# Moving two layer norms into the last output projection, one residual split into the softmax, and giving the routed gate products a fourth bank

### What does this kernel compute?

```python
h = _layernorm(x) * (1 + ca) + sa
x = x + ga * attention(h)      # 16 heads of 128; indexer of 16 heads, top 64 of the causal keys, softmax, @ wo
h = _layernorm(x) * (1 + cb) + sb
x = x + gb * ffn(h)
# ffn: shared(h) * sigmoid(h @ sgate.T) + sum over the top 4 of 16 experts e of
#      coef_e * ((silu(h @ gate_e.T) * (h @ up_e.T)) @ down_e.T)
```

### What does the change do?

The sixth norm moves off the end of the choice of keys and out of heads 0 and 2. Its statistics and normalization follow VectorE's low output half of head 13, and its transposes stand after the first four heads of the last output projection. The seventh is loaded into the buffer that held the probabilities, once all their transposes have landed, and is transposed after the value product of head 15. In the last pipeline the low output half of head h-3 (`o_lo`) moves from after the softmax and the query split into the softmax, behind its first reduction. In the routed experts the first chunk of odd steps uses another bank, so that this chunk waits for the step before the previous one. Blank lines and unchanged code are left out:

```diff
         LNB1 = [PT, OB, PT, OB]
-        LNB5 = [LG[0], LG[1], LG[0], LG[1]]
-        BANKS = {1: LNB1, B + 1: LNB5}
+        BANKS = {1: LNB1}
         QLB = [LG[0], LG[1], SC[0], SC[1]]
...
-            return xt if m < LNS - 1 else xr
+            return xt if m < LNS - 2 else xr
...
                 for t in range(TT):
-                    W(sp, s["lnT_mm"], KT * m)
+                    if m < LNS - 2:
+                        W(sp, s["lnT_mm"], KT * m)
+                    else:
+                        for u in range(2):
+                            for part in (HI, LO):
+                                sp.wait_ge(landed[u][part], 8 * H)
                     if m < B:
...
                         src = x2_d[n]
-                    sp.dma_start(xt[:, t, :], src).then_inc(x_in[t], 16)
+                    sp.dma_start(ln_in(m)[:, t, :], src).then_inc(x_in[t], 16)
...
                                  transpose=True).then_inc(landed[u][part], 16)
-                if at(h, 2):
-                    load_x(B + 2)
...
                     last_heads(sp, last_transposes)
-                    load_gate_weights()
+                    load_x(LNS - 2)
                 for t in range(TT):
...
                     if b == B - 1:
-                        sp.wait_ge(s["lnT_mm"], KT * (LNS - 1))
+                        sp.wait_ge(s["lnT_mm"], KT * (LNS - 2))
                     sp.dma_start((xr if b < B - 1 else xt)[:, t, :], x[b, tok(t), :]).then_inc(xr_in[t], 16)
...
                     load_x(B + 1)
+                if b == B - 1:
+                    load_gate_weights()
                 for t in range(TT):
...
                                        scale=erecs[:, t:t + 1]).then_inc(s["ph_hi"], 1)
-                    if at(h, 0, 2):
-                        ln_affine(B + 1, (h,))
                     if not at(h, H - 2, H - 1):
...
                     last_heads(act, last_body)
+                    ln_sd(B + 1)
                     o_hi(H - 2, g - 1)
+                    ln_affine(B + 1)
+                    ln_sd(B + 2)
                 o_hi(H - 1, g)
...
                     kv_hi(ph + 1)
-                else:
-                    ln_sd(ph + 2)
-                    if do_idx:
-                        act.activation(warm[:], eps_t[:], ACT.Exp)
-                    else:
-                        router_hi()
-                        ln_affine(ph + 2)
+                elif not do_idx:
+                    ln_affine(B + 2)
+                    router_hi()
             for t in range(TT):
...
                     dve.wait_ge(s["x2_ok"], NT - TT + t + 1)
-                link(dve.bn_stats(st6[:, t, :], xt[:, t, :]))
+                link(dve.bn_stats(st6[:, t, :], (ln_in(m) if m < LNS - 1 else xt)[:, t, :]))
                 dve.bn_aggr(mv[:, t, :], st6[:, t, :]).then_inc(s["xn_stat"], 1)
...
                     link(dve.reciprocal(rs[:, t:t + 1], sd[:, t:t + 1]))
-                    dve.tensor_scalar(ln_in(m)[:, t, :], xt[:, t, :], mv[:, t, 0:1], rs[:, t:t + 1],
+                    if m == LNS - 1:
+                        dve.wait_ge(s["lnT_mm"], KT * m)
+                    dve.tensor_scalar(ln_in(m)[:, t, :], (ln_in(m) if m < LNS - 1 else xt)[:, t, :], mv[:, t, 0:1], rs[:, t:t + 1],
                                       ALU.subtract, ALU.mult).then_inc(s["xn_ok"], 1)
...
-                def softmax(h, bs=bs, closed=True, rec=rec):
+                def softmax(h, bs=bs, closed=True, rec=rec, o_lo=o_lo):
...
                                                  -SCALE, 3e38, ALU.add, ALU.min, nmx[:, t:t + 1]).then_inc(s["sm_ok"], 1)
+                        if bs == B - 1 and i == 0 and not at(h, 0, 1, 2):
+                            o_lo(h - 3, gs - 3)
                         if i >= 2:
...
-                def last_body(h, u, o_lo=o_lo, softmax=softmax):
+                def last_body(h, u, softmax=softmax):
                     gs = H * (B - 1) + h
...
                         last_q(h + 1, 1 - u)
-                    if not at(h, 0, 1, 2):
-                        o_lo(h - 3, gs - 3)
                     recips(h, B - 1)
...
                                                  op0=ALU.mult, op1=ALU.subtract).then_inc(s["ph_lo"], 1)
-                    if at(h, 0, 2):
-                        ln_lo(B + 1, (h, h + 1))
...
                     last_heads(dve, last_body)
-                    for h in range(H - 3, H):
-                        o_lo(h, H * bs + h)
-                if ph + 1 >= B and not do_idx:
-                    ln_norm(ph + 2)
+                    o_lo(H - 3, g - 2)
+                    ln_norm(B + 1)
+                    o_lo(H - 2, g - 1)
+                    for t in range(TT):
+                        ln_stats(B + 2, t)
+                    ln_lo(B + 1)
+                    ln_norm(B + 2, stats=False)
+                    o_lo(H - 1, g)
+                    ln_lo(B + 2)
                     router_lo()
...
                     topk(bi, lambda g=g, o_lo=o_lo: o_lo(H - 1, g), 2)
-                    if ph + 1 >= B:
-                        ln_norm(ph + 2)
                 if ph + 1 < B:
                     kv_lo(ph + 1)
-                elif not do_idx:
-                    ln_lo(ph + 2)
                 if do_idx:
...
                         ins = pe.transpose(LNB1[k][:, tok(t)], xt[:, t, tok(k)], ident[:])
-                    ins.then_inc(s["lnT_mm"], 1)
-
-            def ln_sixth(ks):
-
-                pe.wait_ge(s["xn_ok"], TT * (B + 2))
-                for k in ks:
-                    if k >= 2:
-                        pe.wait_ge(s["ln_aff"], KT * (B + 1) + k - 1)
-                    for t in range(TT):
-                        ins = pe.transpose(LNB5[k][:, tok(t)], xt[:, t, tok(k)], ident[:])
                     ins.then_inc(s["lnT_mm"], 1)
...
                               ).then_inc(s["score_mm"], 1)
-                    if at(h, 0, 2):
-                        ln_sixth((h, h + 1))
                     if not at(h, H - 2, H - 1):
...
                     out_head(0, True, False, range(3))
-                    with pe.Fori(1, H // 2) as h:
+                    with pe.Fori(1, H // 4) as h:
+                        out_head(h, False, False, range(3))
+                    ln_transpose(B + 1, B)
+                    with pe.Fori(H // 4, H // 2) as h:
                         out_head(h, False, False, range(3))
                     last_pv(H - 1, 1)
+                    ln_transpose(B + 2, B)
                     for h in range(H // 2, H - 1):
...
                         out_head(h, False, False, (3,))
-                    ln_transpose(ph + 2, ph)
...
         XB = [b[:].bitcast(F16) for b in bk[0:2]]
-        HB = [b[:].rearrange("p (m s) -> p m s", m=2) for b in bk[2:5]]
+        HB = [[b[:].rearrange("p (m s) -> p m s", m=2) for b in (bk[2] if u == 0 else bk[7], bk[3], bk[4])] for u in range(2)]
         RYB = bk[5:7]
...
                         act.wait_ge(s["hr_ok"], CT * i + c - 2)
-                    act.activation(rsg[0:m, c, 0:w], HB[c][0:m, 0, 0:w], ACT.Silu, scale=1.0 / (SX * SW)).then_inc(s["hr_silu"], 1)
+                    act.activation(rsg[0:m, c, 0:w], HB[u][c][0:m, 0, 0:w], ACT.Silu, scale=1.0 / (SX * SW)).then_inc(s["hr_silu"], 1)
                     act.wait_ge(s["hr_ok"], CT * i + c + 1)
...
                         dve.wait_ge(s["hr_lo"], CT * i + c - 2)
-                    dve.scalar_tensor_tensor(out=rhf[0:m, c, 0:w], in0=HB[c][0:m, 1, 0:w], scalar=SH / (SX * SW), in1=rsg[0:m, c, 0:w],
+                    dve.scalar_tensor_tensor(out=rhf[0:m, c, 0:w], in0=HB[u][c][0:m, 1, 0:w], scalar=SH / (SX * SW), in1=rsg[0:m, c, 0:w],
                                              op0=ALU.mult, op1=ALU.mult).then_inc(s["hr_ok"], 1)
...
                         turn(i + 1, 1 - u, (r + 1) % 3)
-                    if not at(i, 0):
+                    if ct == 0:
+                        if not at(i, 0, 1):
+                            pe.wait_ge(s["hr_ok"], CT * i - 5)
+                    elif not at(i, 0):
                         pe.wait_ge(s["hr_ok"], CT * i + ct - 2)
...
                             for a, c in PASSES:
-                                ins = pe.matmul(HB[ct][0:m, g, 0:w], wp13[:, u, a, a0:a0 + m], xT[:, u, c * KT + k, 0:w],
+                                ins = pe.matmul(HB[u][ct][0:m, g, 0:w], wp13[:, u, a, a0:a0 + m], xT[:, u, c * KT + k, 0:w],
                                                 start=(n == 0), stop=(n == 11))
```

### What did one profiled run look like?

The page is one execution under the profiler, slowest core; times in us unless marked ns, Lnnn a source line. Parts: engine busy times, 40 slices in busy tenths (PEclk is TensorE's granted clock), DMA queues, the critical chain, the costliest instruction groups (busy, mean ns, idle before and its releaser), DMA issues. The chain is left out here.

```text
span 1898.3 us, 40409 instructions
## 1 busy us (share of the span) xinstructions
PE 1799.6 (95%) x13328; PEld 1102.3 (58%) x13328; DVE 1396.4 (74%) x3026; ACT 1019.9 (54%) x2043; POOL 387.3 (20%) x610
## 2 busy tenths in 40 slices
PE   6987999999999999999898999999999999999998
PEld 3434555555554555545545444787878778784443
DVE  4878887877777787888746554677777777777986
ACT  4635766257660766548635333556656656654332
POOL 0000000000000000001100572333332333323750
PEclk8998999999999999999899999999999999999999
DMA  9941433133331323326512785688778788867984
GB/s 344 397 141 28 101 66 60 54 81 56 69 78 44 63 56 69 86 67 119 97 40 90 243 293 188 215 286 284 288 276 295 277 281 283 288 232 237 312 273 137
DMA packets 260621, 327.17 MB, mean 172 GB/s; under 512 B 177576, under 2 KB 179112, under 8 KB 253360
## 3 DMA queue, kind: packets, MB, share of 16 engines
q1 hardware_dynamic: 236464, 185.47, 34.1%
q0 software_dynamic: 24064, 140.52, 20.6%
HBM read 216.87 MB, written 67.13 MB: 150 GB/s over the span
## 5 line engine op out<-in xcount | busy, mean ns | idle before, releaser
L2101 PE MATMUL fb<-tiles,wp 128*128 128x256 f16 (+1 forms) x2304 | 226.3, 255 | 12.8 <-DVE rhf L1901 10.9
L1825 DVE SCALAR_TENSOR_TENSOR wp<-raw,wp 128x2816 f16<-128x2816 f32 (+1 forms) x91 | 201.9, 2219 | 43.5 <-ACT wp L1620 43.5
L455 POOL TENSOR_SCALAR erec<-erec 128x1 f32<-128x1 f32 x256 | 53.1, 207 | 884.0 <-DVE erec L895 883.5
L2036 PE MATMUL fb<-wide,wp 128*128 128x512 f16 x1032 | 229.8, 379 | 2.5 <-DVE wp L1825 2.5
L2101 PEld LDWEIGHTS fb<-tiles,wp 128*128 128x128 f16 x2304 | 192.1, 98 | 40.9 <-DVE rhf L1901 18.2
L617 ACT ACTIVATE probs<-probs,nmx 128x512 f32<-128x512 f32 (+3 forms) x256 | 140.6, 550 | 87.8 <-DVE nmx L911 87.6
L2036 PEld LDWEIGHTS fb<-wide,wp 128*128 128x128 f16 x1032 | 100.8, 98 | 124.2 <-DVE wp L1825 2.1
L1620 ACT ACTIVATE wp<-raw 128x2816 f16<-128x2816 f32 (+1 forms) x91 | 166.6, 1831 | 4.9 <-DMA raw<-in_w13s 4.8
L2117 PE MATMUL fb<-wp,rhp 128*128 128x512 f16 (+3 forms) x864 | 163.8, 343 | 0.4 <-DVE wp L1830 0.4
L1677 ACT ACTIVATE rhp<-rhf 128x256 f16<-128x256 f32 (+1 forms) x144 | 54.9, 381 | 193.3 <-DVE rhf L1901 190.2
L1830 DVE SCALAR_TENSOR_TENSOR wp<-raw,wp 128x1536 f16<-128x1536 f32 (+1 forms) x92 | 114.5, 1245 | 49.2 <-ACT wp L1625 49.0
(11 more groups left out here) (300 smaller groups left out, 3434.8 us busy)
## 6 DMA issues: line engine op xcount, KB each, us to landing
raw<-in_w13s SPq DMA_DIRECT2D x43, 512.0 KB, 5.2
sorted_scratch<-zrow SPq DMA_DIRECT2D x20, 1024.0 KB, 13.3
tiles<-sorted_scratch SPq DMA_DIRECT2D x32, 512.0 KB, 4.1
expert_scratch<-yb SPq DMA_DIRECT2D x32, 512.0 KB, 3.5
raw<-in_w2s SPq DMA_DIRECT2D x44, 256.0 KB, 3.3
xt<-in_x SPq DMA_DIRECT2D x20, 256.0 KB, 4.2
oT<-in_wqi SPq DMA_DIRECT2D x4, 1024.0 KB, 7.8
wo<-in_wmod SPq DMA_DIRECT2D x4, 1024.0 KB, 10.9
```

Of the source, the lines that this page charges most:

```text
L1825: dve.scalar_tensor_tensor(out=wp13[:, slot, LO, 0:width], in0=raw13[:, slot, 0:width], scalar=SW, in1=wp13[:, slot, HI, 0:width], op0=ALU ...
L2036: ins = pe.matmul(bank[slot][:], w, hT[:, c, k, blk(b)], start=(i == 0), stop=(i == 11))
L2101: ins = pe.matmul(HB[ct][0:m, g, 0:w], wp13[:, u, a, a0:a0 + m], xT[:, u, c * KT + k, 0:w], start=(n == 0), stop=(n == 11))
```

### How long did it take before?

| | us |
|---|---|
| three runs | 1896.53, 1897.91, 1900.18 |
| median | 1897.91 |
| the profiled execution | 1900.02 |
| its span | 1898.3 |

### What did the forecast say?

TensorE was taken as nearly always busy, gaining where it waits for VectorE: 3.3 + 5.6 + 3.1 + 10.9 = 22.9 us, plus about 5 us of clock, 28 us; some reappears as small waits, so 1871 us, between 1864 and 1885.

### Faster or slower?

Faster: a run takes 0.91% less time than it did.

| | before | changed |
|---|---|---|
| median, us | 1897.22 | 1880.93 |
| lowest to highest of four runs | 1896.51 to 1900.18 | 1878.23 to 1881.93 |
| span of the profiled execution | 1898.3 | 1878.3 |
| TensorE matmul busy | 1799.6 | 1792.8 |
| mean granted TensorE clock | 0.983 | 0.985 |

The changed kernel is faster: 0.9909 of the time before, 95% interval 0.9892 to 0.9926. That is 16.3 us between the medians, where 27 us were forecast (1897.91 to 1871).

The account below looks back on a forecast made before the run.

Parts of the forecast that it names:

- the 10.9 us of waits in the experts: Experts: all 13 waits of at most 0.9 us vanish, the next chunk being asked for a chunk later; 10.9 us.
- the start of the last batch: Before head 0: with the sixth norm gone, TensorE's 2.95 us wait and 0.36 us after head 0 go; 3.3 us.
- the wait before head 2: Last batch, after head 0: this 0.36 us wait goes too, counted within the 3.3 us.
- the waits for the low output half: Last batch's heads: of 11.5 us of TensorE waits in 14 places, 5.6 us go, including the longest, 3.06 us.
- heads 14 and 15: Last two heads: the chain through softmax and probabilities remains, so only about 1 us of their waits goes.
- the heads in between: Most heads of the last batch wait about 0.2 us each; 1.5 us counted, as later reductions start later.
- the clock: Slow matmuls after waits regain speed: about 5 us, of which 3 us at the last batch's start.
- the output projection: Last output projection: the 3.1 us wait for the eighth norm goes, about 1 us of clock returns; sixth norm's transposes only move.
- The feared lengthening of every head by the split inside the softmax: Strongest way to slower: 0.66 us or more per head, norms also delaying the projection; about 1903 us; chance of slower 0.03.

### Why was the prediction right in direction and range, and about 10 us too high in its gain?

The forecast was 1871 us with a range of 1864 to 1885; the kernel took 1880.93. The main cause of what was measured: in the last attention batch and its projection most of TensorE's waits for VectorE went, some 10 us of listed waits, and with them matmuls that ran slow behind them and what a wait costs beyond its listed length: 18.2 us by the traces (179.49 to 161.32 us from the first queries of that batch to the feed-forward part), while the fourth bank in the experts gave nothing (892.6 us from there to the end before, 892.7 after). With the fourth bank alone undone the kernel took 1878.40 us.

**Missed: that the 10.9 us of waits in the experts would vanish with a fourth bank, because the next chunk would be asked for a whole chunk later.** They were 10.6 us after. The step that failed is reading the named releaser as the cause. TensorE's gate and up products in the experts wait for three things that VectorE does one after the other: the split of the weights, the copy of the rows and the read of the bank. The last two end 0.2 us apart (the changed kernel: 1403.99 and 1404.19 us), and the view of waits names the last one to end. Taking it away left the copy, which ended 0.25 us before TensorE started in the kernel before and 0.24 us in the changed one. Behind that stands a second reason: VectorE and ScalarE, which hand each chunk to and fro, needed 32.75 us for three steps and TensorE only 31.74. As long as the exchange takes that long, a wait of TensorE that is taken away in one place has to come back in another. With VectorE's copy moved ahead of its split, into time in which it had waited for ScalarE, the kernel took 1862.60 us and none of the 13 waits was left; with the same copy and three banks 1864.40 us, so the bank did not matter there either.

The Trainium skill ("Perfetto Trace Analysis", Optimization Strategy) says that the same gap repeating on the engine that should be full can mean too few buffers in SBUF or PSUM for the next tile. In this case's trace such a gap, 13 times of 0.8 us, was not that: a further PSUM bank left it as it was. The same page of the Trainium skill (Optimizing Scalar/DVE Operations) says that when ScalarE and VectorE are not full and yet cause gaps on other engines, breaking up instructions may let their work complete sooner. The first half is what the trace shows, with VectorE busy 74% and ScalarE 54% of the span; no instruction of the copy was broken up here, but it was moved ahead of the split, completed sooner, and all 13 gaps went.

**Held: the start of the last batch.** The 5.8 us of the sixth norm stood in front of the residual and of the first query half; with them gone the 2.95 us wait went, and the slow matmuls after it. With its statistics and normalization alone put back there, a wait of 2.72 us and slow matmuls returned, 3.8 us in all up to head 4. Against the forecast, the wait before head 2, which was to go, grew from 0.36 to 1.27 us.

**Held, and partly mis-sized: the waits for the low output half.** Of 11.5 us 5.0 went, where 5.6 were forecast; in heads 14 and 15 and before the projection, where 1 us of gain had been forecast, the three waits were 6.4 us and are 6.5. That stretch still became 1.7 us shorter, as the matmuls turned slow one value product later. But the heads in between gained more than forecast: 3.65 us over ten heads instead of 1.5, as each wait of 0.21 us lengthened a head by 0.38. With the low half put back the kernel took 1886.22 us and a head 6.39 us instead of 5.91; the low half moved alone in the kernel before saved 6.4 us.

**Held, but for the clock: the output projection.** The 3.15 us wait for the eighth norm went, and the transposes of the sixth take 1.75 us there that they gave up in the heads. But the first products of the projection ran slow in the changed kernel's profile (3.31 us where they took 1.95), so the stretch is only 0.2 us shorter; in the trace with the fourth bank undone, which has the same code there, it took 36.26 us, 1.6 less than before. The next stretch, in which the clock was lower before, is 1.1 us shorter. **Held in part: the clock.** 5 us were forecast; 3.0 us came back at head 0, 1.4 in the value product of head 1 and 1.1 behind the projection, but the end of the heads stayed slow, and the projection's start became so.

The feared lengthening of every head by the split inside the softmax did not come: TensorE's heads became shorter. In the kernel before VectorE waited 0.58 us for TensorE in each of them, which was there to spare.

Without its expert term the sum would have been 28 - 10.9 = 17.1 us, against 16.3 between the medians and 18.2 in the traces. That it comes so close is partly luck: the wait before head 2, the last three waits and the slow start of the projection gave some 3.8 us less than forecast, and the ten heads in between and the later slowing behind them about as much more.

### What carries over to other kernels?

Before a buffer is added for a wait, list everything that the waiting instruction needs and when each ended; if two end within a few tenths of a microsecond on the same engine, taking away the later one buys at most their distance (here 0.3 us of listed waits in 13 places, and no time). In a loop, ask first which engines never wait for the one that idles: they set the pace, and only their chain is worth shortening, for example by moving work into a wait that they already have. Short waits in a dense row of matmuls cost more here than the profile lists (0.38 us for a listed 0.21), so a 0.2 us wait in every head was worth removing.

### What did the runs show of the hardware?

A listed wait was not the whole cost. From the start of the down products to the next gate products it took 4.85 us with a listed wait of 0.80 (1404.23 - 1399.38) and 3.89 us without one (1399.49 - 1395.60): 0.96 us. In the heads, 0.21 us listed were 0.38 us (6.28 us a head before, 5.90 in most heads of the changed kernel). Both times some 0.16 us more went than was listed; that this is the refilling of the pipeline of matmuls was not tested.

The clock did not follow the length of the waits alone. The view by stretches gives, for the last two heads with their waits up to the first products of the projection, first the changed kernel, then the one with the low half put back (us, busy times, granted clock, share of the DMA engines, GB/s):

```profile
913.50:931.20 17.70, 12.63 (x112) 9.57 (x113) 15.57 (x52) 12.08 (x32) 1.52 (x8) 0.71 0.75 136
```

```profile
922.00:936.10 14.10, 10.23 (x118) 7.54 (x119) 12.35 (x39) 9.76 (x24) 1.58 (x6) 1.00 0.52 96
```

TensorE waited 1.64, 2.33 and 2.55 us in the first and 2.81, 2.21 and 1.58 us in the second, 6.5 and 6.6 in all. Yet the first was granted 0.71, a mixture of the levels of 1.2 and 2.4 GHz, and the second 2.4 GHz throughout. Nor does the code decide it: with the fourth bank alone undone, which leaves these heads and the projection as they are in the changed kernel, TensorE waited 1.66, 2.33 and 1.99 us, the granted clock was 0.89 over the same rows, and from the scores of head 14 to the transposes of the eighth norm it took 52.36 us against 55.18. That is some 2.8 us of difference between single traces which no edit made there, so stretches with such waits were compared by their waits and not by their length alone. What decides it stays open.
